# Graph network, gate layer: the last tile of each odd group gathered by TensorE with kept one-hots

**Profile.** How to read it: one execution, slowest core, us unless ns; L and a number is a source line. 1 busy time by engine, 2 the same in 40 slices (tenths; PEclk the granted TensorE clock), 3 DMA queues, 4 the chain that set the end, 5 groups by cost and what they waited for, 6 DMA issues and landing times.

```text
span 3580.5 us, 58751 instructions
## 1 busy us (share of the span) xinstructions
PE 2732.9 (76%) x19895; PEld 1976.9 (55%) x19896; DVE 2272.8 (63%) x3813; ACT 561.4 (16%) x974; POOL 1414.8 (40%) x1447
## 2 busy tenths in 40 slices
PE   3777777999999899978878888786567765667754
PEld 0121112999999877766666666665344443444433
DVE  6998888733333553368989888886455555555555
ACT  0011222400000141111111111111111111111111
POOL 0000000000000000017777777771777777777772
PEclk9899899799999989989999989995776678776686
DMA  0000000000000000014334333331333333333331
GB/s 27 0 0 0 0 0 0 3 2 2 2 2 2 1 4 1 1 41 106 101 93 102 97 94 97 102 84 37 91 90 91 91 91 91 91 90 91 91 89 26
DMA packets 109268, 180.96 MB, mean 51 GB/s; under 512 B 38949, under 2 KB 73287, under 8 KB 109049
## 3 DMA queue, kind: packets, MB, share of 16 engines
q0 software_dynamic: 58016, 108.47, 12.1%
q1 hardware_dynamic: 51033, 69.40, 7.0%
HBM read 172.96 MB, written 4.80 MB: 50 GB/s over the span
## 4 chain that ended last, share of the span: by engine, by line
POOL 33%; issue 11%; DMA 5%; DVE 5%; PE 1%; DVEq 0%; ACT 0%; POOLq 0%
POOL gate_rows L1258 21%; POOL msg_rows L920 12%; DMA msg_rows<-h_rows,all_src_i 4%; DVE msg_pick L996 1%; DVE msg_rows L1025 1%; DMA first_rows<-pre_first 0%; PE gate_sums L1429 0%; DVEq L1039 0%; DVE gate_gated L1326 0%; DVE msg_aggT L1034 0%; DVE pre_first L1090 0%; DMA gate_rows<-first_rows,all_src_i 0%; DVE msg_rows L1002 0%; DVE all_h L100 0%; DVE all_h L1390 0%
## 5 line engine op out<-in xcount | busy, mean ns | idle before, releaser
L1258 POOL DMA_INDIRECT gate_rows<-first_rows,all_src_i x784 | 756.9, 965 | 243.5 <-issue 238.5
L920 POOL DMA_INDIRECT msg_rows<-h_rows,all_src_i x637 | 636.5, 999 | 194.0 <-issue 186.1
L1119 PE MATMUL msg_sums<-msg_parts,msg_pick 125*128 125x288 bf16 x3675 | 524.3, 306 | 145.0 <-DVE msg_pick L996 144.4
L908 POOL IOTA msg_node_no<- 125x25 f32 x1 | 0.2, 161 | 1592.1 <-POOLq L631 1592.1
L561 PE MATMUL hop_sums<-dense_work,dense_counts 125*128 125x192 f16 x6250 | 520.6, 247 | 14.2 <-DVE dense_t L515 6.5
L1429 PE MATMUL gate_sums<-gate_onehot,gate_passed 128*97 128x64 f32 x1584 | 253.7, 344 | 361.5 <-DVE gate_onehot L1356 361.5
L561 PEld LDWEIGHTS hop_sums<-dense_work,dense_counts 125*128 125x128 f16 x6250 | 518.1, 98 | 16.6 <-DVE dense_t L515 7.1
L1119 PEld LDWEIGHTS msg_sums<-msg_parts,msg_pick 125*128 125x128 bf16 x3675 | 371.6, 104 | 281.0 <-DVE msg_pick L996 167.4
L996 DVE TENSOR_TENSOR msg_pick<-msg_sums,msg_node_no 125x3200 bf16<-125x3200 f32 x147 | 508.0, 3484 | 1.7 <-ACT msg_sums L932 1.0
L1429 PEld LDWEIGHTS gate_sums<-gate_onehot,gate_passed 128*97 128x97 f32 x1584 | 235.9, 253 | 445.2 <-DVE gate_onehot L1356 445.1
L1320 DVE TENSOR_TENSOR gate_rows<-gate_rows,gate_sums 128x1536 f32<-128x1536 f32 x98 | 172.0, 1755 | 450.1 <-DMA gate_rows<-first_rows,all_src_i 450.1
(11 more groups left out here) (239 smaller groups left out, 2559.7 us busy)
## 6 DMA issues: line engine op xcount, KB each, us to landing
msg_edge<-edges SPq DMA_DIRECT2D x98, 384.0 KB, 6.6
gate_edge<-edges SPq DMA_DIRECT2D x98, 128.0 KB, 2.1
gate_rows<-first_rows,all_src_i POOLq DMA_INDIRECT x784
msg_rows<-h_rows,all_src_i POOLq DMA_INDIRECT x637
msg_src_row<-src_rows SPq DMA_DIRECT2D x49, 187.5 KB
first_rows<-pre_first SPq DMA_DIRECT2D x6, 375.0 KB
all_x<-x SPq DMA_DIRECT2D x1, 1171.9 KB
h_rows<-all_h SPq DMA_DIRECT2D x6, 187.5 KB
```

The lines of the kernel that those rows point to most:

```text
L920: nc.gpsimd.indirect_dma_start(out=rows[:, r, k, :], out_offset=None, in_=table, in_offset=bass.IndirectOffsetOnAxis(ap=src_i[:, at:at + 1 ...
L1119: last = nc.tensor.matmul(got_rows[i % WIDE], pick[:, i % WIDE, j, :], parts[:, j, :], start=(j == 0), stop=(j == NT - 1))
L1258: nc.gpsimd.indirect_dma_start(out=rows[:, r, k, :], out_offset=None, in_=table, in_offset=bass.IndirectOffsetOnAxis(ap=src_i[:, at:at + 1 ...
```

**Timings so far.**

| | us |
|---|---|
| median of 3 runs | 3585.31 (3583.51 to 3588.69) |
| the profiled execution's own time | 3582.33 |
| its span | 3580.5 |
| busy: TensorE, its weight loads | 2732.9, 1976.9 |
| busy: VectorE, ScalarE, GpSimd | 2272.8, 561.4, 1414.8 |
| message stage, about 1620 to 2435 us of the span: TensorE busy, granted clock | 657.77, 0.93 |
| gate stage, about 2500 to 3540 us of the span: TensorE busy, granted clock | 661.27, 0.72 |

**Task.**

```python
def _L3_gnn_ref(x, edge_index, edge_attr, mW1, mb1, mW2, mb2, gW1, gb1, gW2, gb2, uW1, ub1, uW2, ub2, ln_g, ln_b):
    src, dst = (edge_index[0], edge_index[1])
    edge_input = jnp.concatenate([x[src], edge_attr], axis=-1)     # 96 + 32 values
    messages = _gelu(edge_input @ mW1 + mb1) @ mW2 + mb2
    gates = jax.nn.sigmoid(_gelu(edge_input @ gW1 + gb1) @ gW2 + gb2)
    aggregated = jax.ops.segment_sum(messages * gates, dst, num_segments=x.shape[0])
    combined = jnp.concatenate([x, aggregated], axis=-1)
    update = _gelu(combined @ uW1 + ub1) @ uW2 + ub2
    h = x + update
    ...                                                            # layer norm
h = jnp.maximum(_layernorm(x, axis=-1), 0.0)
x = x + _L2_gnn_ref(h, edge_index, edge_attr_96, ...)   # segment_sum(relu(h[src] + edge_attr), dst), two products
h = jnp.maximum(_layernorm(x, axis=-1), 0.0)
x = x + _L3_gnn_ref(h, edge_index, edge_attr_32, ...)
```

**Change tried.** In the gate stage GpSimd gathers 7 tiles instead of 8 in odd groups. The eighth is gathered by TensorE: 25 one-hot blocks times three bf16 parts of the table, 75 products of 125x192, accumulated on the PSUM region that already holds this tile's edge product. VectorE adds the other seven tiles and copies the eighth. The one-hots are those of the message stage's third gathered tile of each pair. They now rotate through two buffers there, are stored to memory (125 x 3200 bf16, 0.8 MB per pair), and loaded again in the gate stage. At the passage, the bias comes in as a 97th row of the first product; ScalarE copies the product out and rounds it, and VectorE and ScalarE make the second and third part within the pipeline, which has one turn more on VectorE and two on ScalarE.

```diff
         self.aggT = m.sb("aggT", [D + 1, N + SPAN], F32)
-        self.hT = m.sb("hT", [D, N], F32)
+        self.hT = m.sb("hT", [D + 1, N], F32)
         self.first = m.sb("first", [NP, 2, 4, 2 * D], F32)
-        self.wh = m.sb("wh", [D, 2 * D], F32)
+        self.wh = m.sb("wh", [D + 1, 2 * D], F32)
+        self.parts = m.sb("parts", [NP, NT, 3, 2 * D], BF16)
         self.we = m.sb("we", [4 * DE, 4 * 2 * D], F32)
-        self.b1 = m.sb("b1", [NP, 2 * D], F32)
...
         self.first_out = m.sem("first_out"); self.first_stored = [m.sem(f"first_stored{i}") for i in range(2)]
         self.table = nc.dram_tensor("first_rows", [N, 2 * D], F32, kind="Internal").ap()
         row = lambda v, n: v.unsqueeze(0).to_broadcast([n, v.shape[0]])
-        self.loads = [(self.wh[:, 0:D], mw1[0:D, :]), (self.wh[:, D:2 * D], gw1[0:D, :]),
-                      (self.b1[:, 0:D], row(mb1, NP)), (self.b1[:, D:2 * D], row(gb1, NP)),
+        self.loads = [(self.wh[0:D, 0:D], mw1[0:D, :]), (self.wh[0:D, D:2 * D], gw1[0:D, :]),
+                      (self.wh[D:D + 1, 0:D], row(mb1, 1)), (self.wh[D:D + 1, D:2 * D], row(gb1, 1)),
                       (self.gw2[:, :], row(gw2.rearrange("d a -> (d a)"), EP)), (self.gb2[:, :], row(gb2, EP)),
...
-        parts = m.sb("parts", [NP, NT, 3 * D], BF16)
+        pick = m.sb("pick", [NP, WIDE + 1, NT, EP], BF16)
+        rest_of = [rows[0:NP, r, :, :].rearrange("p k d -> p (k d)").rearrange("p (n d) -> p n d", d=2 * D) for r in range(2)]
+        parts = pre.parts[:, :, :, :].rearrange("p t a d -> p (t a d)")[:, 0:NT * 3 * D].rearrange("p (t d) -> p t d", t=NT)
         src_row = m.sb("src_row", [NP, 2, WIDE * EP], I32)
...
-        hid = m.sb("hid", [D, 2, 4 * NP], F32)
+        hid = onehot[0:D, :, :, :].rearrange("p a k w -> p (a k w)")[:, 0:8 * NP].rearrange("p (a w) -> p a w", a=2)
...
+            def keep_pick(c):
+                i = WIDE * c + WIDE - 1
+                sp.wait_ge(picked, i + 1)
+                sp.dma_start(g["picks"][c, :, :], pick[:, slot_of(i), :, :].rearrange("p t e -> p (t e)")
+                             ).then_inc(kept[c % 2], 16)
...
-                c = group // 2 + 2
-                if group % 2 == 0 and c < NG // 2:
-                    load_row(c)
+                if group % 2 == 0 and group >= 4:
+                    load_row(group // 2)
+                if group % 2 == 0 and group >= RING - 1:
+                    keep_pick((group - RING + 1) // 2)
...
+            for c in range((NG - RING + 1) // 2, NG // 2):
+                keep_pick(c)
+            for i in range(2):
+                sp.wait_ge(kept[i], 16 * ((NG // 2 + 1 - i) // 2))
...
+            nc.gpsimd.memset(hT[D:D + 1, :], 1.0).then_inc(pre.agg_cleared, 1)
+            pool.wait_ge(pre.agg_cleared, 1)
             nc.gpsimd.memset(pre.aggT[:, :], 0.0).then_inc(pre.agg_cleared, 1)
...
+            def copy_first(q):
+                m0, n = GROUPS[q]
+                act.wait_ge(first_ready, q + 1)
+                if q >= 2:
+                    act.wait_ge(pre.first_stored[q % 2], 16 * (q // 2))
+                got = sums[0:NP, 0:2, :].rearrange("p b (a d) -> p (b a) d", d=256)[:, 0:n, 0:2 * D]
+                nc.scalar.activation(first[:, q % 2, 0:n, :], got, ACT.Copy).then_inc(pre.first_out, 1)
+                nc.scalar.activation(pre.parts[:, m0:m0 + n, 0, :], got, ACT.Copy).then_inc(first_rounded, 1)
+
+            def round_rest(q):
+                m0, n = GROUPS[q]
+                act.wait_ge(first_rest, q + 1)
+                nc.scalar.activation(pre.parts[:, m0:m0 + n, 1, :], rest_of[q % 2][:, 0:n, :],
+                                     ACT.Copy).then_inc(rest_rounded, 1)
+
...
-            for turn in range(last_q + 2):
+            for turn in range(last_q + 4):
                 if turn + 1 < last_q:
                     hide(turn + 1)
-                if turn >= 2:
+                if 2 <= turn < last_q + 2:
                     turn_out(turn - 2)
                 if turn < last_q:
                     root(turn)
+                if 3 <= turn < last_q + 3:
+                    copy_first(turn - 3)
+                if turn >= 4:
+                    round_rest(turn - 4)
 
...
+                            dve.wait_ge(kept[c % 2], 16 * (c // 2))
                     at = i % WIDE * EP
                     source = wide[c % 2][:, at:at + EP].unsqueeze(1).to_broadcast([NP, NT, EP])
-                    nc.vector.tensor_tensor(pick[:, i % WIDE, :, :], source, spread(node_no[:, :], EP),
+                    nc.vector.tensor_tensor(pick[:, slot_of(i), :, :], source, spread(node_no[:, :], EP),
                                             ALU.is_equal).then_inc(picked, 1)
...
-            def bias_first(q):
+            def take_rest(q):
                 m0, n = GROUPS[q]
-                dve.wait_ge(first_ready, q + 1)
+                dve.wait_ge(first_rounded, q + 1)
                 if q >= 2:
-                    dve.wait_ge(pre.first_stored[q % 2], 16 * (q // 2))
-                got = sums[0:NP, 0:2, :].rearrange("p b (a d) -> p (b a) d", d=256)
-                nc.vector.tensor_tensor(first[:, q % 2, 0:n, :], got[:, 0:n, 0:2 * D],
-                                        pre.b1[:, :].unsqueeze(1).to_broadcast([NP, n, 2 * D]),
-                                        ALU.add).then_inc(pre.first_out, 1)
-
-            dve.wait_ge(pre.loaded, 16 * (len(pre.loads) + 8))
-            for turn in range(len(GROUPS) + 3):
+                    dve.wait_ge(first_split, q - 1)
+                got = sums[0:NP, 0:2, :].rearrange("p b (a d) -> p (b a) d", d=256)[:, 0:n, 0:2 * D]
+                nc.vector.tensor_tensor(rest_of[q % 2][:, 0:n, :], got, pre.parts[:, m0:m0 + n, 0, :],
+                                        ALU.subtract).then_inc(first_rest, 1)
+
+            def take_last(q):
+                m0, n = GROUPS[q]
+                dve.wait_ge(rest_rounded, q + 1)
+                nc.vector.tensor_tensor(pre.parts[:, m0:m0 + n, 2, :], rest_of[q % 2][:, 0:n, :],
+                                        pre.parts[:, m0:m0 + n, 1, :], ALU.subtract).then_inc(first_split, 1)
+
+            for turn in range(len(GROUPS) + 4):
                 if turn < len(GROUPS):
                     norm_rows(turn)
-                if turn >= 3:
-                    bias_first(turn - 3)
+                if 3 <= turn < len(GROUPS) + 3:
+                    take_rest(turn - 3)
+                if turn >= 4:
+                    take_last(turn - 4)
 
...
                     pe.wait_ge(pre.first_out, q)
+                    pe.wait_ge(first_rest, q)
...
+            pe.wait_ge(pre.agg_cleared, 1)
...
-        hid = m.sb("hid", [D, 2, 4 * NP], F32)
+        hid = onehot[0:D, :, :, :].rearrange("p a k w -> p (a k w)")[:, 0:8 * NP].rearrange("p (a w) -> p a w", a=2)
+        pick = m.sb("pick", [NP, 2, NT, EP], BF16)
...
+            def load_pick(c):
+                if c >= 2:
+                    sp.wait_ge(edge_mixed, 2 * c - 2)
+                sp.dma_start(pick[:, c % 2, :, :].rearrange("p t e -> p (t e)"),
+                             g["picks"][c, :, :]).then_inc(picked[c % 2], 16)
             for group in range(SLOTS):
                 load_edges(group)
+            load_pick(0)
             for group in range(SLOTS, NG):
                 sp.wait_ge(edge_mixed, group - SLOTS + 1)
                 load_edges(group)
+                if group % 2:
+                    load_pick(group // 2)
             for i, (m0, m1) in enumerate(CHUNKS):
                 sp.wait_ge(written, i + 1)
...
-                for k in range(GT):
+                for k in range(GT - group % 2):
...
             def add_edges(group):
                 turn, r = divmod(group, RING)
-                dve.wait_ge(rows_ready[r], 16 * GT * (turn + 1))
+                by_dma = sum(GT - i % 2 for i in range(r, group + 1, RING))
+                dve.wait_ge(rows_ready[r], 16 * by_dma)
                 dve.wait_ge(edge_mixed, group + 1)
                 to = rows[:, r, :, :].rearrange("p k d -> p (k d)")
                 b = 3 * (group % 2)
                 products = sums[:, b:b + 3, :].rearrange("p b w -> p (b w)")
-                nc.vector.tensor_tensor(to, to, products, ALU.add).then_inc(added, 1)
+                if group % 2 == 0:
+                    nc.vector.tensor_tensor(to, to, products, ALU.add).then_inc(added, 1)
+                else:
+                    own = (GT - 1) * 2 * D
+                    nc.vector.tensor_tensor(to[:, 0:own], to[:, 0:own], products[:, 0:own],
+                                            ALU.add).then_inc(most_added, 1)
+                    dve.wait_ge(most_added, group // 2 + 1)
+                    nc.vector.tensor_copy(to[:, own:], products[:, own:GT * 2 * D]).then_inc(added, 1)
...
-                for half, bank, to, frm, end in ((0, b, 0, 0, BANK), (0, b + 1, 0, BANK, wide),
-                                                 (1, b + 1, split, 0, split), (1, b + 2, 0, split, wide)):
```

(43 more changed lines are left out.)

**Estimate beforehand.** GpSimd's issue of gathers was taken to bound the gate stage before and after. The sum was 3585 - 63 (fewer gathers) + 8 (passage) + 3 (odd delays) = 3533 us, range 3522 to 3575.

**Effect.** About level: a run takes 0.37% more time than it did.

The changed kernel takes 3600.53 us (median of 9 runs, 3596.14 to 3605.5), the kernel before 3586.68 us (median of 9): a ratio of 1.0037, 95% interval 1.0027 to 1.0048. It is slower by about 14 us, or 0.4%, where 3533 us was forecast. The profiled execution has a span of 3596.5 us, against 3580.5.

What follows compares the result with a forecast made beforehand.

Steps and rivals of the forecast that it cites:

- the copying of the one-hots to memory and back: Message and gate stages: copying one-hots out and in, 0.8 MB per pair, should be hidden; 3 us allowed for odd delays.
- GpSimd's gathers set the pace before and after: Gate stage: GpSimd's issue of gathers sets the pace and stays the bound; a pair goes from 20.4 to 19.1 us.
- one gather less in each of 49 pairs: Gate stage: one of 16 gathers per pair goes, 49 x 1.28 = 63 us saved.
- 6.3 us per pair for the new products: TensorE, gate stage: 75 products of 192 columns at 83 ns each, 6.3 us per pair at nearly full clock.
- a clock like that of the message stage: TensorE, gate stage: granted clock expected like the message stage's 0.91, since the new work fills its gaps.
- The feared case of a clock left at 0.7: TensorE, gate stage: clock stays at 0.7, loop takes 22.1 us per pair, kernel about 3680 us; chance of slower 0.10.
- One more VectorE pass per node group: Passage to gate stage: about 0.9 us, seven times; 8 us together with the extra pipeline turn.
- one more turn of the pipeline: Passage to gate stage: one extra pipeline turn, 8 us together with the additional VectorE passes.

**Why the prediction was wrong.**

**The main cause.** The prediction took the copying of the one-hots to memory and back as hidden, with 3 us allowed. That step failed: the message stage became 60.9 us longer (814.7 to 875.6), more than the 46.7 us that the gate stage gained, and with the stores left out 49.4 of these 60.9 us were gone. Each store of 0.8 MB was started by the end of the one-hots it stores, half a microsecond before VectorE's sequencer loads the bounds of the group's loop from on-chip memory. This load takes 0.75 us and hides behind the addition; meeting the store it took 2.46 us, 49 times, 84 us in all, on the engine with the least slack in that stage. The first 29 us went into its waits for gathers, which vanished; 55 us were left. With the stores left out (but for the first two) the excess over 0.75 us per load is 3.7 us, the stage takes 826.2 us and the kernel 3548.6 us. With the same stores, all of them, merely started after the odd group's addition, the excess is 0.4 us and the kernel takes 3553.3 us, a ratio of 0.9921 to the kernel before.

**What the delay is and is not.** It is not the traffic: a copy of the same size from memory to memory at the same moments left the loads at 0.75 us (two of 98 long, both at real stores) and the kernel at 3551.06 us, though in fewer and larger packets. Nor is it DMA into on-chip memory: in the gate stage of the changed kernel the loads of one-hots write 0.8 MB per pair, in packets of the same size as the stores', and the register loads there took at most 0.79 us, also the 39 that ran beside such packets. It is DMA that reads on-chip memory. TensorE's register loads were held up by the stores too, to 3.13 us in the mean, but that is not the path: VectorE waited 1.8 us for TensorE in the whole message stage. The delay lasts: a register load 5.6 us after the start of a store still took 2.49 us, so starting each store after the even group's addition, some 1.5 us later, only moved the delay to the next group (3592.55 us). The Trainium skill, page "SBUF — State Buffer", section "SBUF: two separate sides", says that engine ports and DMA ports cannot contend with each other. For the instruction beside which the store runs the trace agrees: VectorE's one-hots took 3483 ns in the mean with the stores and 3484 ns in the kernel before. The sequencers' register loads, 2.46 us instead of 0.75, do not behave as that sentence would have them; whether such a load goes through an engine port at all is not shown here, and for it the measurement decides. The page "DMA: Bandwidth & Descriptors" of the Trainium skill, section "Latency and other measured facts", gives a floor of about 600 ns for such a load; here the undisturbed one took 0.742 us at least, which lies above that floor, so the trace agrees.

**VectorE was the engine to look at.** The prediction named no engine that paces the message stage and used that stage only as a sample for the clock. Before the change the chain there ran mainly through GpSimd's gathers, and VectorE was close behind: its own window, 2000 to 2100 us, showed it busy for 88.68 of 100 us, and it waited for gathers for only 29 us in 815. So an added wait on VectorE had 29 us to hide in, and what went beyond that had to appear in the time. In the changed kernel the chain there runs through VectorE.

**The gate stage: right in kind, too large.** The prediction had GpSimd's gathers set the pace before and after, and priced one gather less in each of 49 pairs at 1.28 us, 63 us. That GpSimd stays the bound was right. Its idle time in the stage is its own issue (223.7 of 224.2 us), and VectorE's additions waited 7.6 us for TensorE's new products in 890 us. The saving of 63 us was mis-sized: it measured 46.7. The 735 gathers took 986 ns instead of 965, or 1.291 us from start to start instead of 1.270, which takes back 735 x 0.021 = 15 us. With the loads of one-hots left out of the gate stage they still took 982 ns, and with the stores left out of the message stage 984. So neither is the main part of it. The median gather took 946 ns before and after; the difference lies in the longest ones. Before, 82 gathers took over 1.05 us, 13.9 us above the median together; after, 89 did, 29.7 us above it. All of them ran beside VectorE's gate sums or its one-hots times gates: 74 and 8 before, 48 and 41 after. So the new rhythm of VectorE in odd groups is the likely cause, but no run changed it alone, and it stays open.

**TensorE and its clock: right.** Forecast were 6.3 us per pair for the new products and a clock like that of the message stage (0.91 in the window of 100 us). Measured: 311.3 us / 49 = 6.4 us, and a granted clock of 0.85 in the window that had 0.76 before, and 0.86 to 0.91 in four others of 100 us. The feared case of a clock left at 0.7, with a kernel of 3680 us, did not come; the kernel became slower for another reason. The rise paid for part of the work: edge products and message sums fell from 671.2 to 535.2 us.

**The passage: right that it is small, too large.** One more VectorE pass per node group, for the three bf16 parts of the table, and one more turn of the pipeline were forecast at 8 us; measured were 1.8 us (74.0 to 75.8 us from last addition to first gather).

**What is left beside the stores.** With no store the message stage still takes 826.2 us instead of 814.7, and the gathers there 1015 ns instead of 999, 10 us over 637 of them. This was not taken apart further; the new places of tiles in memory and the rotation of the one-hots' buffers are among what is left. The kernel with all stores, started after the odd group's addition, has a span 28.3 us below the kernel before (3552.2 and 3580.5), where 52 was forecast: the gathers of its gate stage took 48.9 us less instead of 63, its message stage 22.1 us more instead of 3 (its gathers there took 1030 ns, 20 us more over 637), and its passage 0.2 us less instead of 8 more.

**What to carry to other kernels.**

A transfer that is small in bandwidth can hit something that takes under a microsecond and sits on the path: look at what the sequencers do at the moment when it starts, register loads and loop bounds included, which the busy times do not count. Here the store out of on-chip memory did least harm when it was started just before VectorE went into its longest instructions (one long register load of 98). That moving it helped is only proven by the distribution of the loads, since the median (0.754 us) looked healed in the run where half of them still took 2.36 us. When a change feeds a stage from an earlier one, price the earlier stage first, by its pacing engine and by the one that is close behind.

**What the hardware showed that was not expected.**

- A sequencer's register load from on-chip memory takes 0.74 to 0.83 us undisturbed, and 2.46 us (VectorE) or 3.13 us (TensorE) in the mean of the 49 that met a DMA store of 125 x 6400 bytes out of on-chip memory. Stores of partitions 32 to 124 alone gave 1.37 us (VectorE), with the table in partition 0. DMA into on-chip memory in packets of the same size, and memory-to-memory copies of 0.8 MB, gave none of it.
- The effect lasts about 8 us from the start of such a store, nearly as long as its packets (they end 8.5 us after it): VectorE's loads that began 5.2 to 6.0 us after it took 2.36 us in the mean, one that began 8.25 us after it took 1.129 us, and those that began 8.6 us after it or later took the usual 0.75 us.
